# Compact projection weights, keep-awake products as pieces, and a new order of pieces in a two-layer attention and FFN kernel

**Profile.** The page is one execution under the profiler, slowest core; times in us unless marked ns, Lnnn a source line. Parts: engine busy times, 40 slices in busy tenths (PEclk is TensorE's granted clock), DMA queues, the critical chain, the costliest instruction groups (busy, mean ns, idle before and its releaser), DMA issues.

```text
span 148.7 us, 3328 instructions; the slowest of 8 cores (141.1 to 148.7 us)
## 1 busy us (share of the span) xinstructions
PE 113.3 (76%) x1264; PEld 86.5 (58%) x1264; DVE 93.5 (63%) x298; ACT 60.2 (40%) x156; POOL 33.5 (23%) x46
## 2 busy tenths in 40 slices
PE   6689936895869939999969399929855835997651
PEld 2165513774537739989959299827555722874231
DVE  3500898879672562257727735559889899826951
ACT  3003959681207643765593166402330542203010
POOL 6560000994011210131020000103000592020011
PEclk9999999689999986999999959987999995559985
DMA  6699999300000000000000003996008940000000
GB/s 114 161 296 348 290 279 264 88 4 0 0 4 2 4 0 0 4 0 0 7 0 0 0 15 82 217 313 274 0 11 100 266 172 4 0 4 0 18 0 20
DMA packets 10098, 12.50 MB, mean 84 GB/s; under 512 B 857, under 2 KB 7265, under 8 KB 10082
## 3 DMA queue, kind: packets, MB, share of 16 engines
q1 hardware_dynamic: 9666, 11.89, 29.3%
q10 hardware_dynamic: 416, 0.39, 0.9%
HBM read 12.07 MB, written 0.21 MB: 83 GB/s over the span
## 4 chain that ended last, share of the span: by engine, by line
PE 30%; DVE 30%; issue 16%; DMA 11%; ACT 5%; POOL 4%; SPq 2%; POOLq 0%; DVEq 0%; ACTq 0%
PE DOWN L834 7%; PE UP L824 6%; DMA OHR<-scratch_positions 5%; DMA masks_in<-in_masks 5%; DVE cx L1266 2%; DVE GV L1263 2%; DVE dots L1243 2%; PE RING L892 2%; DVE prod L1240 2%; PE MISC L629 1%; ACT hT L545 1%; PE UP L640 1%; PE RING L895 1%; SPq L320 1%; PE SUM L723 1%
## 5 line engine op out<-in xcount | busy, mean ns | idle before, releaser
L545 ACT ACTIVATE hT<-UP,M 128x128 f32<-128x128 f32 x72 | 20.0, 372 | 11.8 <-PE UP L824 11.3
L640 PE MATMUL UP<-idle_rows 128*128 128x512 bf16 x61 | 20.2, 472 | 2.0 <-DVE idle_rows L974 1.2
L834 PE MATMUL DOWN<-W,hT 128*128 128x128 f32 x144 | 20.4, 294 | 0.0
L834 PEld LDWEIGHTS DOWN<-W,hT 128*128 128x128 f32 x144 | 18.6, 205 | 0.5 <-issue 0.2
L582 ACT ACTIVATE GV<-RING 128x256 f32<-128x256 f32 x10 | 6.3, 628 | 23.2 <-PE RING L895 23.2
L824 PE MATMUL UP<-xnTf,W 128*128 128x128 f16 x216 | 15.6, 228 | 0.0
L364 POOL TENSOR_TENSOR rstd<-ve,mhalf 128x1 f32<-128x1 f32 x8 | 5.2, 656 | 44.9 <-DVE ve L932 44.9
L892 PE MATMUL RING<-TAB,OHM 128*128 128x32 f16 x320 | 10.0, 180 | 6.9 <-issue 5.2
L892 PEld LDWEIGHTS RING<-TAB,OHM 128*128 128x128 f16 x320 | 9.4, 99 | 9.3 <-issue 8.1
L824 PEld LDWEIGHTS UP<-xnTf,W 128*128 128x128 f16 x216 | 14.0, 103 | 0.7 <-issue 0.2
L640 PEld LDWEIGHTS UP<-idle_rows 128*128 128x128 bf16 x61 | 6.9, 119 | 9.2 <-issue 3.9
(11 more groups left out here) (272 smaller groups left out, 231.0 us busy)
## 6 DMA issues: line engine op xcount, KB each, us to landing
OHM<-scratch_positions SPq DMA_DIRECT2D x8, 512.0 KB, 8.6
w1f<-in_w SPq DMA_DIRECT2D x3, 768.0 KB, 11.0
W<-in_w SPq DMA_DIRECT2D x3, 768.0 KB, 15.3
OHR<-scratch_positions SPq DMA_DIRECT2D x4, 160.0 KB, 7.2
M<-in_mats SPq DMA_DIRECT2D x1, 591.5 KB, 13.7
W<-in_w SPq DMA_DIRECT2D x1, 512.0 KB
OHR<-scratch_positions SPq DMA_DIRECT2D x4, 96.0 KB, 3.6
keys_in<-in_keys SPq DMA_DIRECT2D x1, 337.0 KB, 6.4
```

What stands on the lines that cost most here:

```text
L545: last = act.activation(hT[:, i % HSLOTS, chunk], UP[:, i % 2, chunk], ACT.Silu, scale=1.0 / W1SCALE, bias=b1c[:, piece[2] * NC + c:piece[ ...
L640: pe.matmul(UP[:, bank], idle_rows[:, 0:128], idle_rows[:], start=True, stop=True)
L834: last = pe.matmul(o, hT[:, i % HSLOTS, c * T:(c + 1) * T], W2[:, e, c, :], start=(c == 0), stop=(c == NC - 1))
```

**Timings so far.**

| | us |
|---|---|
| median of 3 runs | 151.03 (150.46 to 151.4) |
| the profiled execution | 150.48 |
| its span on the slowest core | 148.7 |
| PE busy | 113.3 (76%) |
| DVE busy | 93.5 (63%) |
| ACT busy | 60.2 (40%) |
| keep-awake products, PE busy | 20.2 (61 of them) |
| keys and weights Wk, one transfer | 337.0 KB, 6.4 to landing |
| weights Wq, one transfer | 256.0 KB, 6.8 to landing |

**Reference program.**

```python
x = x + tanh(g_xattn[0]) * L0_xattn(layernorm(x), ctx, mask)   # 16 heads of 8, 154 keys
x = x + tanh(g_ffn[0])   * L0_ffn(layernorm(x))                # router, top 2 of 8 experts, + shared
x = x + tanh(g_xattn[1]) * L1_xattn(ctx, ctx, layernorm(x))    # 5 taps at computed positions
x = x + tanh(g_ffn[1])   * L1_ffn(layernorm(x))                # one of 8 matrices, by argmax

def L0_ffn(xf):                              # all 8 experts are computed and weighted
    gates = softmax(relu(xf @ Wr1 + br1) @ Wr2 + br2)
    tg, ti = top_k(gates, 2); tg = softmax(tg / 2)
    out = silu(xf @ Ws1 + bs1) @ Ws2 + bs2
    for e in range(8):
        out += sum(tg * (ti == e)) * (silu(xf @ We1[e] + be1[e]) @ We2[e] + be2[e])

def L1_xattn(k, v, q, mask):                 # loc_x from the query, floor and fraction
    off = Qp @ Woff.T + boff                 # 16 heads x 5 taps
    ix = f(mod(ref + off + loc, length)); x0 = floor(ix); dx = ix - x0
    sk = 0.5 * ((1 - dx) * K[x0] + dx * K[x0 + 1])             # the same for V
    ctx = softmax(Qh . sk / sqrt(8)) . sv
```

**Patch.** Three things. Wq and Wk arrive as 128 columns each; the new pieces Qx (on ACT) and Kx (on DVE) write the spread tiles, and the zero columns are set at the start. The keep-awake products become pieces Z, two products each, that can stand anywhere (nine Z pieces; the first ten products and those inside A1.0.0, G3a.1 and G3d.1 stay, 51 in all instead of 61). Y is parted into Yw and Y. The order of all pieces is new: among others Rw goes from before the keys to behind A1.0.5, W0 far back, Y.0 behind U.0.7, G1.1.1 and Nb ahead of Pk.1.0.

```diff
 ORDER = """
-    A0s.0 P.0 A0a.0 A0b.0 Rw.0 K.0-1 Sh.0 W0.0 A1.0.0-1 Sh.1 A1.0.2-3 Sh.2 A1.0.4-5 A2.0 A0s.1 A3.0.4 Sl.3 A0a.1
-    Sl.7 Sl.0-1 Sl.6 Sl.4 A3.0.0 A0b.1 A3.0.1-2 B.0 V.0 A3.0.3 A1.1.0-1 A4.0 A1.1.2-3 A4t.0 A1.1.4 Sl.8 A1.1.5 Sl.2
-    Sl.5 A5a.0 A5b.0 A2.1 A3.1.4 F0s.0 F0a.0 A3.1.0 F0b.0 A3.1.1 F0c.0 A3.1.2-3 F0g.0 A4.1 U.0.0 A4t.1 A5a.1 F0h.0
-    Y.0 U.0.1 D.0.0 A5b.1 U.0.2 F0s.1 F0d.0 U.0.3 D.0.1-2 F0a.1 U.0.4 F0b.1 D.0.3 F0c.1 U.0.5-6 R.0.0-2 F0e.0 F0g.1
-    R.0.3 D.0.4-5 U.0.7 F0h.1 Rb.0 U.0.8 D.0.6 R.0.4-5 U.1.0 R.0.6 D.0.7-8 R.0.7-8 F2.0 G0s.0 U.1.1-2 F0d.1 D.1.0
-    U.1.3 G0a.0 L.0 D.1.1 G0c.0 U.1.4 D.1.2 T.0 U.1.5 G0d.0 R.1.0 U.1.6 R.1.1 D.1.3 T.1 U.1.7 R.1.2 F0e.1 D.1.4
-    U.1.8 D.1.5 R.1.3 O.0.0 D.1.6 Rb.1 R.1.4 G0b.0 Ot.0 R.1.5-6 D.1.7-8 R.1.7-8 F2.1 G0s.1 O.0.1 G1.0.0 G0a.1 G1.0.1
-    Pk.0.0 O.0.2 O.0.4 G0c.1 G1.0.2 O.0.3 G0d.1 M.1.0-1 C.1.0 M.1.2 C.1.1 M.1.3 C.1.2 M.1.4 C.1.3-4 G1.0.3 Pk.0.1
-    G1.0.4 Pk.0.2 N.0 Pk.0.3-4 G2a.0 G0b.1 Ot.1 G2b.0 G1.1.0 G2c.0 O.1.2 Pk.1.0 O.1.3 G1.1.1 G3a.0 Pk.1.1 G1.1.2
-    O.1.4 Pk.1.2 Nb.0 G3b.0 G1.1.3 G3s.0 G1.1.4 Pk.1.3 G3c.0 Pk.1.4 G2a.1 G3d.0 G2b.1 G2c.1 G3a.1 G3b.1 G3s.1 G3c.1
-    G3d.1
+    P.0 Qx.0 A0s.0 A0a.0 Kx.0 A0b.0 K.0-1 A1.0.0 Sh.0-1 A1.0.1-3 Z.0 A1.0.4 Sh.2 A1.0.5 Rw.0 Sl.1 A2.0 A0s.1 Sl.6
+    Z.1 A0a.1 V.0 Sl.3 A3.0.4 Sl.4 A3.0.0 Sl.7 A0b.1 A3.0.1-3 Sl.8 Sl.2 W0.0 Sl.0 A1.1.0 A4.0 A1.1.1-2 Sl.5 A1.1.3
+    A4t.0 A1.1.4 B.0 A1.1.5 A5a.0 A5b.0 A2.1 Z.2 A3.1.4 F0s.0 A3.1.0 F0a.0 A3.1.1 F0b.0 A3.1.2 F0c.0 A3.1.3 A4.1
+    A4t.1 F0g.0 U.0.0 F0h.0 A5a.1 U.0.1 A5b.1 U.0.2-3 D.0.0 F0s.1 D.0.1 F0d.0 D.0.2 F0a.1 U.0.4 F0b.1 R.0.0 U.0.5
+    D.0.3 F0c.1 R.0.1 F0e.0 R.0.2 Yw.0 D.0.4 U.0.6 R.0.3 D.0.5 U.0.7 F0g.1 Y.0 Rb.0 R.0.4 D.0.6 R.0.5 U.0.8 U.1.0
+    R.0.6 D.0.7-8 F0h.1 R.0.7-8 U.1.1 F2.0 G0s.0 L.0 Z.3 U.1.2 G0a.0 D.1.0 G0c.0 R.1.0 U.1.3 D.1.1 U.1.4 R.1.1 F0d.1
+    D.1.2 G0d.0 D.1.3 T.0 Z.4 U.1.5 R.1.2 F0e.1 R.1.3 T.1 Rb.1 D.1.4 U.1.6-7 R.1.4 D.1.5-6 U.1.8 D.1.7 R.1.5 G0b.0
+    R.1.6 Z.5 O.0.0 Ot.0 D.1.8 R.1.7 G1.0.0 O.0.1 R.1.8 F2.1 G1.0.1 G0a.1 G0s.1 Pk.0.0 O.0.2 Z.6 G0c.1 O.0.3 G1.0.2
+    G0d.1 M.1.0-1 O.0.4 C.1.0 M.1.2 C.1.1 M.1.3 Z.7 G1.0.3 Pk.0.1 G1.0.4 C.1.2 Pk.0.2-3 M.1.4 C.1.3 Pk.0.4 N.0 C.1.4
+    G2a.0 Ot.1 G2b.0 G0b.1 G1.1.0-1 O.1.2 G2c.0 Nb.0 Pk.1.0 O.1.3 G3a.0 Pk.1.1 O.1.4 G1.1.2 G3b.0 G1.1.3 Pk.1.2
+    G3s.0 G1.1.4 Pk.1.3 G3c.0 Pk.1.4 G2a.1 G3d.0 G2b.1 G2c.1 Z.8 G3a.1 G3b.1 G3s.1 G3c.1 G3d.1
 """
...
+        def by_head(w):
+            return w[:].rearrange("p g (j c) -> p (g j) c", c=32)
+
+        def thrice(w, compact):
+            dst = by_head(w)[:, :, 0:3 * DK].rearrange("p h (r d) -> p h r d", d=DK)
+            return dst, compact.rearrange("p (h d) -> p h d", d=DK).unsqueeze(2).broadcast_to((128, H, 3, DK))
...
-            act.dma_start(Wq4[:].rearrange("p g c -> p (g c)"), wq4).then_inc(ld_q, 16)
+            act.dma_start(Wq_in[:], wq).then_inc(ld_q, 16)
...
+                if kind == "Qx":
+                    act.wait_ge(ld_q, 16)
+                    act.activation(*thrice(Wq4, Wq_in[:]), ACT.Identity).then_inc(wq_ready, 1)
...
+            idle_in = ["front"]
+            def idle():
+                if idle_in[0] == "front":
+                    awake(2)
+                elif idle_in[0] == "SUM":
+                    pe.wait_ge(ot_ready, NB)
+                    for _ in range(2):
+                        pe.matmul(SUM[:], idle_rows[:, 0:128], idle_rows[:], start=True, stop=True)
+                else:
+                    pe.wait_ge(h_ready, len(ups))
+                    pe.wait_ge(ohp_ready, 5)
+                    awake(2, 1)
...
-                if piece == ("G1", 0, 0):
-                    pe.wait_ge(h_ready, len(ups))
-                    awake(3)
-                elif piece == ("G0a", NB - 1):
-                    awake(4)
-                elif piece == ("G0d", NB - 1):
-                    awake(7)
-                elif kind == "G1" and b == NB - 1 and piece[2] >= 2:
-                    awake(2, 1)
+                if kind == "Z":
+                    idle()
+                elif piece == ("U", 0, 0):
+                    idle_in[0] = "SUM"
+                elif piece == ("G3b", 0):
+                    idle_in[0] = "UP"
...
                 elif kind == "A2":
-                    awake(4)
...
+            dve.memset(by_head(Wq4)[:, :, 3 * DK:], 0.0)
+            dve.memset(by_head(Wk4)[:, :, 3 * DK:], 0.0)
...
+                if kind == "Kx":
+                    dve.wait_ge(ld_k, 16)
+                    dve.tensor_copy(*thrice(Wk4, Wk_in)).then_inc(wk_ready, 1)
...
-                elif kind == "Y":
+                elif kind == "Yw":
                     dve.wait_ge(ld_mats, 16)
                     step(dve.tensor_reduce(wmean[:], Wq1, AX.X, ALU.add))
                     step(dve.tensor_scalar(wmean[:], wmean[:], -1.0 / 128, None, ALU.mult))
                     dve.tensor_scalar(Wq1, Wq1, wmean[:], None, ALU.add).then_inc(wqc_ready, 1)
...
+                elif kind == "Y":
                     dve.wait_ge(misc_ready, m + 1)
```

More of the change, by code:

```diff
@@ L48 @@
 ROW_BV, ROW_SML, ROW_OFF, ROW_B, ROW_N = 0, 128, 148, 228, 868
-K_CTX, K_W, K_N = 0, 162, 674
+K_CTX, K_W, K_N = 0, 162, 290
 S_GATE, S_LOGIT, S_U, S_N = 0, 4, 12, 20
 ORDER = """
-    A0s.0 P.0 A0a.0 A0b.0 Rw.0 K.0-1 Sh.0 W0.0 A1.0.0-1 Sh.1 A1.0.2-3 Sh.2 A1.0.4-5 A2.0 A0s.1 A3.0.4 Sl.3 A0a.1
-    Sl.7 Sl.0-1 Sl.6 Sl.4 A3.0.0 A0b.1 A3.0.1-2 B.0 V.0 A3.0.3 A1.1.0-1 A4.0 A1.1.2-3 A4t.0 A1.1.4 Sl.8 A1.1.5 Sl.2
-    Sl.5 A5a.0 A5b.0 A2.1 A3.1.4 F0s.0 F0a.0 A3.1.0 F0b.0 A3.1.1 F0c.0 A3.1.2-3 F0g.0 A4.1 U.0.0 A4t.1 A5a.1 F0h.0
-    Y.0 U.0.1 D.0.0 A5b.1 U.0.2 F0s.1 F0d.0 U.0.3 D.0.1-2 F0a.1 U.0.4 F0b.1 D.0.3 F0c.1 U.0.5-6 R.0.0-2 F0e.0 F0g.1
-    R.0.3 D.0.4-5 U.0.7 F0h.1 Rb.0 U.0.8 D.0.6 R.0.4-5 U.1.0 R.0.6 D.0.7-8 R.0.7-8 F2.0 G0s.0 U.1.1-2 F0d.1 D.1.0
-    U.1.3 G0a.0 L.0 D.1.1 G0c.0 U.1.4 D.1.2 T.0 U.1.5 G0d.0 R.1.0 U.1.6 R.1.1 D.1.3 T.1 U.1.7 R.1.2 F0e.1 D.1.4
-    U.1.8 D.1.5 R.1.3 O.0.0 D.1.6 Rb.1 R.1.4 G0b.0 Ot.0 R.1.5-6 D.1.7-8 R.1.7-8 F2.1 G0s.1 O.0.1 G1.0.0 G0a.1 G1.0.1
-    Pk.0.0 O.0.2 O.0.4 G0c.1 G1.0.2 O.0.3 G0d.1 M.1.0-1 C.1.0 M.1.2 C.1.1 M.1.3 C.1.2 M.1.4 C.1.3-4 G1.0.3 Pk.0.1
-    G1.0.4 Pk.0.2 N.0 Pk.0.3-4 G2a.0 G0b.1 Ot.1 G2b.0 G1.1.0 G2c.0 O.1.2 Pk.1.0 O.1.3 G1.1.1 G3a.0 Pk.1.1 G1.1.2
-    O.1.4 Pk.1.2 Nb.0 G3b.0 G1.1.3 G3s.0 G1.1.4 Pk.1.3 G3c.0 Pk.1.4 G2a.1 G3d.0 G2b.1 G2c.1 G3a.1 G3b.1 G3s.1 G3c.1
-    G3d.1
@@ L76, in order, with build @@
     return pieces
-def build(nc, x, keys, masks, consts, wq4, rows, mats, w1, w2, w8, b8_src, out):
+def build(nc, x, keys, masks, consts, wq, rows, mats, w1, w2, w8, b8_src, out):
     ctx = ExitStack()
@@ L100, in build @@
         selT = sb("selT", [128, NG, NQ, 32], BF16)
+        Wq_in = sb("Wq_in", [128, 128])
         Wq4 = sb("Wq4", [128, NG, 128])
@@ L103, in build @@
         ctxP = keys_in[:, K_CTX:K_W]
-        Wk4 = keys_in[:, K_W:K_N].rearrange("p (g c) -> p g c", g=NG)
+        Wk_in = keys_in[:, K_W:K_N]
+        Wk4 = sb("Wk4", [128, NG, 128])
         bqkc = cst[:, C_BQK:C_BQK + 8].rearrange("p (w g) -> p w g", w=2)
@@ L251, in build @@
         ld_w2 = [sem(f"ld_w2_{i}") for i in range(NE // 3)]
-        (dve_done, act_done, pool_done, pre_pool, pre_dve, gate_ready, lg_ready, noise_ready, k4_ready, k_ready, bqkl_ready, ones_ready, rows_ready, km_ready, nhk_ready, nhq_ready, xg_ready, wog_ready, wqc_ready, kv_ready, x2_ready, xb_ready, xr_ready, x3_ready, xt_ready, xtv_ready, xc_ready, qr_ready, qx_ready, wfin_ready,
+        (dve_done, act_done, pool_done, pre_pool, pre_dve, gate_ready, lg_ready, noise_ready, k4_ready, wk_ready, wq_ready, k_ready, bqkl_ready, ones_ready, rows_ready, km_ready, nhk_ready, nhq_ready, xg_ready, wog_ready, wqc_ready, kv_ready, x2_ready, xb_ready, xr_ready, x3_ready, xt_ready, xtv_ready, xc_ready, qr_ready, qx_ready, wfin_ready,
          cr_ready, v_ready, v_read, off_ready, mask_ready, keymask_ready, tab_ready, chosen_ready, chosenT_ready, wsel_ready, misc_ready, misc_free, var_ready, rstd_ready, xn_ready, nmt_ready, q4_ready,
@@ L258, in build @@
             sem(n) for n in (
-                "dve_done act_done pool_done pre_pool pre_dve gate_ready lg_ready noise_ready k4_ready k_ready bqkl_ready ones_ready rows_ready km_ready nhk_ready nhq_ready xg_ready wog_ready wqc_ready kv_ready x2_ready xb_ready xr_ready x3_ready xt_ready xtv_ready xc_ready qr_ready qx_ready wfin_ready "
+                "dve_done act_done pool_done pre_pool pre_dve gate_ready lg_ready noise_ready k4_ready wk_ready wq_ready k_ready bqkl_ready ones_ready rows_ready km_ready nhk_ready nhq_ready xg_ready wog_ready wqc_ready kv_ready x2_ready xb_ready xr_ready x3_ready xt_ready xtv_ready xc_ready qr_ready qx_ready wfin_ready "
                 "cr_ready v_ready v_read off_ready mask_ready keymask_ready tab_ready chosen_ready chosenT_ready wsel_ready misc_ready misc_free var_ready rstd_ready xn_ready nmt_ready q4_ready "
@@ L450, in _ @@
                 m = misc_at.get(piece)
```

(22 more changed lines are left out.)

**After the run.** Faster: a run takes 7.6% less time than it did.

The changed kernel takes 139.96 us (139.03 to 141.6) against 151.22 us (150.46 to 151.62): ratio 0.924, 95% interval 0.917 to 0.931, so about 11.5 us of 151 are gone.

The account below looks back on a forecast made before the run. No one engine but a chain from engine to engine, in the list's order, was taken to bound the kernel. Gains of 3.5 + 2 + 3 = 8.5 us, 7.0 kept, gave 151.0 - 7.0 = 144.0 us, range 139.5 to 149.5.

Parts of the forecast that it names:

- 3.5 us at the front: Front, ahead of the first attention: keys some 4 us earlier, less half a microsecond for the constants, so 3.5 us kept.
- 2 between attention and FFN: Between attention and FFN: TensorE's waits of 1.11 and 1.42 us shrink with Y behind U.0.7; 2 of 2.5 us counted.
- 3 in the gather: Gather of block 1: DVE's waits of 1.21, 2.31 and 0.86 us shrink; 3 of 4.4 us counted.
- 1.5 for new waits: Whole kernel: DVE works as much and a new order makes new waits, so 7.0 of 8.5 us are kept.
- the keys some 4 us earlier: Front: a quarter of the weights sent, spreading on ACT and DVE, constants moved back; key products some 4 us earlier.
- the spread of the row of constants: Behind block 0's scores: costs perhaps half a microsecond, where TensorE waits for DVE's maxima anyway.

**Why the prediction held in the sum and missed in its terms.**

The forecast was 144.0 us, in a range of 139.5 to 149.5, from three gains: 3.5 us at the front, 2 between attention and FFN, 3 in the gather, less 1.5 for new waits. The measured 139.96 us, 11.3 us gained, lies at the range's edge, and the terms are otherwise divided. That it fell inside the range is in part luck: one term was short by more than 5 us, and the other two were too large.

**Main cause: the new order of the FFN.** With that order and its three keep-awake pairs alone in the kernel before, the time went from 150.68 to 142.93 us, 7.75 of the 11 us, where the forecast counted 2. This term, between attention and FFN, is the step that failed. It read two waits of TensorE (1.11 and 1.42 us) ahead of the second expert product, the second of them for Y, a folding of offset weights, and nothing behind it. Three things were missed:

- The clock behind the wait. Before, the twelve products of the second expert's first layer took 1.35 to 1.49 us behind Y's wait on six of the eight cores, and 0.83 us where the clock read 1.00; in the changed kernel the granted clock is 1.00 through the FFN of all cores, where the median was 0.93 before. With Y put back ahead of the second expert in the changed kernel, the wait was 4.93 us, the clock behind it 0.67 for 8 us, and the time 147.31 us.
- TensorE's next wait, 2.44 us ahead of the positions of block 0. The table product (T.0) stood ahead of the positions in the list and shares their PSUM bank, and DVE emptied it only after the whole chain of positions. The change puts it behind, and the wait is 0.57 us. From the closed sum of block 0 to its positions it took 12.0 us before and 7.0 after.
- DVE's wait for those positions to come back by DMA, 2.5 us in the median, with four sums of block 1 queued behind it. With positions earlier and two of those four sums ahead of the wait, 0.4 us are left. With the pieces between the two sums put back, and the three keep-awake pairs there left out, the time was 146.63 us, and both waits had returned. How much of this the pairs make by the clock was not parted.

Y and these pieces, each put back alone, cost 7.4 and 6.7 us, more together than the FFN order gained, so they are not shares of it: in the new front Y waits 4.93 us, not 1.42.

**The front was not 3.5 us by itself.** Its first half came as forecast, with the keys some 4 us earlier: the key products start 4.1 us sooner, the first scores 5.3. But the spread of the row of constants, forecast at half a microsecond behind the scores, took 3.26 us there on five of the eight cores, at a granted clock of 0.50, and from the last maxima to their turn the lead fell from 4.5 us to 2.7. From there to the first exponentials it fell to 0.7: the values' products, a keep-awake pair and the turn of block 1's layernorm now stand ahead of them. It was 1.3 us at the last values' product and 0.0 at the first expert product, which the new list puts behind the turn of those values, by the medians. Alone the front made the kernel 1% slower, 153.22 against 150.68 us, because it moves the router's chain behind the last values and Y, still ahead of the second expert, then waited 4.93 us. In company of the new FFN and gather, front and compact weights bring the ratio to the kernel before from 0.941 to 0.924, about 2.6 us. What compact weights bring without the new front was not tried.

**The gather was too large in the sum.** DVE's waits there did shrink, from 4.4 us in three lines to 1.0. But the whole from the sum of block 1 to the last table copy went only from 34.4 to 33.0 us, and adding the gather's order to that of the FFN moved the ratio by 0.6 points, within the intervals. In that stretch DVE is busy 28.4 us before and 29.1 after; all its idle time there was 6.0 us and is 3.9, as other waits came in.

**The clock fell in the first attention, not in the FFN.** With 51 keep-awake products instead of 61 and the new order, the granted clock from 16 to 26 us was 0.56 in the median of the cores (0.50 to 0.74), where it had been 0.99; the FFN ran at 1.00. Eight more keep-awake products in the attention put the fall off and left the time at 140.28 us.

The three gaps named above, two on TensorE and one on DVE, were the FFN's, and each has its releaser in its own line of the trace.

**What to carry to other kernels.**

When one list sets the order on all engines, price a reorder stage by stage from marks in the trace (first product, closed sum, last copy), and list every wait in the stage, not only those at its entry. A piece that is harmless in one order can hold everything in another: the new front made the kernel 1% slower alone and gained 1.7 points where Y had moved too, so test parts of a reorder in company as well as alone. Early gains must be followed to the next stage's first product before they are counted.

**What the runs showed of the hardware.**

Y's wait, put back ahead of the second expert, cost more than its length: 7.4 us for 4.93 us of waiting. Behind it, on core 0, the granted clock was 0.67 in the mean of the next 8 us, and the second expert's twelve 128x128 products took 1.49 us at 0.50, where the first expert's took 0.83 us at 1.00. Cut into stretches of 0.5 us over all eight cores, the trace of the kernel before reads 0.50 or 1.00 in 2,251 of 2,335 stretches and that of the changed kernel in 2,108 of 2,192, and the rest read a value between the two.

The clock also fell behind shorter stops: on core 1 of the changed kernel TensorE was busy 1.87 of 4 us and then 1.27 of 2 us, its longest stop in them 1.98 us, before it ran at 0.50 from 16 to 26 us. With eight more keep-awake products it was busy 2.85 of 4 and 1.56 of 2 us, its longest stop 1.12 us, and was still at 0.98 up to 22 us.
